# A two-layer attention and expert kernel: another order of its pieces, and zero products placed in that order

## The chip, the cores and the metric

The kernel runs on the 8 cores of one Trainium2 chip. Each core holds two of the 16 batch rows, and no core talks to another. The metric is the device time in microseconds (us) of the slowest core.

## What is computed

Two transformer layers run one after the other on `x` of 16 x 128 x 128 (batch, token, feature). Cut to what matters:

```
t2 = mha(x, x, x);      x = layernorm(x + t2)            # layer 0
t2 = mha(x, mem, mem);  x = layernorm(x + t2)
x  = layernorm(x + moe(x))     # 8 experts of 512 hidden units, ReLU, top 2
xn = rmsnorm(x);  h = x + mha(xn, xn, xn, mask)          # layer 1
hn = rmsnorm(h);  h = h + mha(hn, enc, enc, mask2)
hn = rmsnorm(h);  out = h + moe(hn)  # 8 experts and a shared one, SiLU
```

`mha` has 16 heads of 8 features: softmax(q k / sqrt(8)) v, then an output matrix.

## The kernel before

Each core works through four attention stages (`st` 0 to 3: self and cross attention of layer 0, then of layer 1) and two expert blocks (`l` 0 and 1), for its two batch rows `b` 0 and 1. The work is cut into small pieces, and the string `ORDER` lists all of them once, as `name.b.stage.part`. Every engine walks the same string in its own program and executes the pieces that it has a part in. So `ORDER` sets the order of the instructions on TensorE, ScalarE, VectorE and GpSimd. Semaphores carry the dependences; every engine executes strictly in its order, so a piece that waits holds all that stand behind it. SyncE's queue of loads is written by hand and does not depend on `ORDER`.

The pieces that matter here, for one `b` and stage: `kproj` and `qproj` (L351, L369) project keys, values and queries. `kh`, `qh`, `qf` on ScalarE (L625, L641) round them, `ab`, `va`, `qa`, `ka` on VectorE (L744 to L781) split them, `kc`, `ql`, `kb` on GpSimd do the rest of the splitting. `s1` (L382, four parts) makes scores whose maximum over the keys `mx` (L783) takes; `nm`, `nt`, `sc`, `sd` bring that shift back to the matmul's operand; `s2` (L436, four parts) makes shifted scores, `ex` (L664) their exponentials, `av` (L474) the weighted values, `ot0` and `ot1` copy them out, `tk` (L486) turns them token-major. `nr`, `hb`, `at`, `op`, `rs`, `pw`, `yn`, `fm`, `ns` are normalisation, output matrix, residual, norm and the turn back to feature-major. In the expert blocks `h` (L518) is the first product, `hr` and `hs` its activation, `y` (L534) the second, `ad` adds it up. `ib` (L621) is a copy of the identity matrix to bf16 on ScalarE; it waits for the load `CV[:, N_COLS:]` (semaphore `const_in`). `masks` (L906 on) turns the integer masks `MI` into addends on VectorE; only stages 2 and 3 need them.

TensorE also multiplies zeros. `keep_clock(bank, n)` (L345) issues `n` matmuls of 128x512 bf16 zeros into a bank that is free at that time. Six such products stand ahead of everything (`WARM_UP`). The others are tied to real pieces: 4 and 3 ahead of the first `s1`, 3 ahead of `s1.b.st.0`, 2 ahead of `s2.b.st.0` and 3 ahead of `fm.b.st`, in stages 0 and 1, for both `b`. That makes 36 besides the first six.

Of the kernel before, what the change touches and what calls it, by code (L numbers as in the profile page):

```python
# [96 lines left out]
mx.1.0.1 ot1.0.0 s1.1.0.3 nm.1.0.0 tk.0.0 mx.1.0.2 nt.1.0.0 kproj.0.1 sc.1.0.0 sd.1.0.0 nr.0.0
s2.1.0.0 kh.0.1 mx.1.0.3 hb.0.0 at.0.0 nm.1.0.1 ex.1.0.0 nt.1.0.1 op.0.0 sd.1.0.1 sc.1.0.1
av.1.0.0 rs.0.0 s2.1.0.1 s2.1.0.2 ex.1.0.1 ab.0.1 pw.0.0 ex.1.0.2 va.0.1 s2.1.0.3 kc.0.1 yn.0.0
fm.0.0 ex.1.0.3 av.1.0.1 av.1.0.2 ns.0.0 ot0.1.0 av.1.0.3 qproj.0.1 ot1.1.0 af.0.0 tk.1.0 qh.0.1  # L100
qf.0.1 kb.0.1 qa.0.1 nr.1.0 s1.0.1.0 s1.0.1.1 ql.0.1 mx.0.1.0 s1.0.1.2 hb.1.0 kproj.1.1 at.1.0
mx.0.1.1 s1.0.1.3 kh.1.1 mx.0.1.2 op.1.0 nm.0.1.0 rs.1.0 nt.0.1.0 sc.0.1.0 sd.0.1.0 pw.1.0
mx.0.1.3 s2.0.1.0 yn.1.0 ex.0.1.0 nm.0.1.1 af.1.0 ab.1.1 fm.1.0 nt.0.1.1 s2.0.1.1 ns.1.0 va.1.1
sc.0.1.1 sd.0.1.1 qproj.1.1 kc.1.1 ex.0.1.1 s2.0.1.2 qh.1.1 s2.0.1.3 ex.0.1.2 qa.1.1 av.0.1.0
av.0.1.1 ex.0.1.3 kb.1.1 av.0.1.2 ot0.0.1 qf.1.1 s1.1.1.0 av.0.1.3 mx.1.1.0 s1.1.1.1 ot1.0.1
s1.1.1.2 ql.1.1 mx.1.1.1 tk.0.1 nm.1.1.0 s1.1.1.3 nr.0.1 nt.1.1.0 sd.1.1.0 sc.1.1.0 hb.0.1
mx.1.1.2 s2.1.1.0 at.0.1 mx.1.1.3 op.0.1 ex.1.1.0 nm.1.1.1 rs.0.1 s2.1.1.1 av.1.1.0 ex.1.1.1
nt.1.1.1 sd.1.1.1 pw.0.1 sc.1.1.1 av.1.1.1 yn.0.1 ot0.1.1 af.0.1 fm.0.1 s2.1.1.2 ns.0.1 s2.1.1.3
ex.1.1.2 lg.0.0 h.0.0.0 ex.1.1.3 rank.0.0 av.1.1.2 hr.0.0.0 av.1.1.3 h.0.0.1 le.0.0 ot1.1.1
y.0.0.0 gates.0.0 masks.0 gt.0.0 tk.1.1 gc.0.0 hr.0.0.1 b2.0.0 h.0.0.2 h.0.0.3 ad.0.0.0 hr.0.0.2  # L110
xb.0.0 nr.1.1 y.0.0.1 hb.1.1 y.0.0.2 ad.0.0.1 at.1.1 hr.0.0.3 op.1.1 h.0.0.4 rs.1.1 y.0.0.3
hr.0.0.4 ad.0.0.2 pw.1.1 h.0.0.5 ad.0.0.3 yn.1.1 h.0.0.6 af.1.1 hr.0.0.5 y.0.0.4 y.0.0.5 ad.0.0.4
hr.0.0.6 fm.1.1 h.0.0.7 ad.0.0.5 ns.1.1 lg.1.0 y.0.0.6 hr.0.0.7 rank.1.0 h.1.0.0 ad.0.0.6 y.0.0.7
hr.1.0.0 h.1.0.1 ad.0.0.7 le.1.0 j1.0 y.1.0.0 hr.1.0.1 gates.1.0 pw.0.2 j2.0 gt.1.0 h.1.0.2 gc.1.0
b2.1.0 hr.1.0.2 h.1.0.3 ad.1.0.0 pw.0.3 xb.1.0 yn.0.2 y.1.0.1 fm.0.2 y.1.0.2 ad.1.0.1 hr.1.0.3
h.1.0.4 ad.1.0.2 ns.0.2 kproj.0.2 hr.1.0.4 qproj.0.2 y.1.0.3 kh.0.2 qh.0.2 ab.0.2 qf.0.2 y.1.0.4
va.0.2 kc.0.2 qa.0.2 ad.1.0.3 h.1.0.5 ad.1.0.4 ql.0.2 ka.0.2 h.1.0.6 hr.1.0.5 s1.0.2.0 kb.0.2
hr.1.0.6 s1.0.2.1 mx.0.2.0 h.1.0.7 mx.0.2.1 y.1.0.5 nm.0.2.0 nt.0.2.0 s1.0.2.2 ad.1.0.5 hr.1.0.7
sd.0.2.0 s1.0.2.3 mx.0.2.2 y.1.0.6 sc.0.2.0 mx.0.2.3 y.1.0.7 nm.0.2.1 ad.1.0.6 s2.0.2.0 ad.1.0.7
j1.1 nt.0.2.1 s2.0.2.1 ex.0.2.0 sd.0.2.1 sc.0.2.1 pw.1.2 av.0.2.0 ex.0.2.1 s2.0.2.2 j2.1 s2.0.2.3  # L120
ex.0.2.2 mz.0.2 ex.0.2.3 av.0.2.1 pw.1.3 av.0.2.2 ot0.0.2 av.0.2.3 yn.1.2 cw.0.2 ot1.0.2 fm.1.2
ns.1.2 tk.0.2 kproj.1.2 nr.0.2 qproj.1.2 kh.1.2 hb.0.2 qh.1.2 kproj.0.3 ab.1.2 at.0.2 ka.1.2
kc.1.2 op.0.2 kh.0.3 qa.1.2 qf.1.2 va.1.2 kb.1.2 rs.0.2 s1.1.2.0 s1.1.2.1 mx.1.2.0 pw.0.4 ql.1.2
mx.1.2.1 yn.0.3 nm.1.2.0 fm.0.3 s1.1.2.2 ab.0.3 ns.0.3 s1.1.2.3 va.0.3 kc.0.3 mx.1.2.2 nt.1.2.0
qproj.0.3 sc.1.2.0 sd.1.2.0 mx.1.2.3 qh.0.3 s2.1.2.0 qf.0.3 qa.0.3 s2.1.2.1 kb.0.3 ex.1.2.0
nm.1.2.1 s1.0.3.0 ex.1.2.1 nt.1.2.1 av.1.2.0 ql.0.3 sd.1.2.1 sc.1.2.1 s1.0.3.1 mx.0.3.0 s2.1.2.2
# [1062 lines left out]
```

## Time and profile before

| what | value |
|---|---|
| median of 3 runs | 161.33 us (161.31 to 161.62) |
| the profiled execution's own time | 160.65 us |
| its span on the slowest core, core 6 | 158.9 us |
| spans of the 8 cores | 155.9 to 158.9 us |
| busy: PE, DVE, ACT, POOL | 145.9, 104.5, 76.4, 48.6 us |

The span runs from a core's first instruction to its last. PE is TensorE, DVE VectorE, ACT ScalarE, POOL GpSimd. The profiled execution's own time is 1.75 us more than its longest span, and 0.68 us less than the median. Busy shares are averages over stretches with different limits; the stretches are told apart below. Zeros count as busy.

### The profile page before, as it was taken

What the parts mean: (1) busy time and instruction counts of PE and PEld (TensorE: products, weight loads), DVE (VectorE), ACT (ScalarE), POOL (GpSimd) and SP (SyncE); (2) the same over time, 40 slices, a digit from 0 to 9 for tenths busy, and PEclk for the clock granted to TensorE, in tenths of its full rate; (3) what the DMA queues carried; (4) which work ended last, traced back from release to release, by engine and by line L of the source; (5) the groups of instructions that cost most, each with busy time, mean ns of one, the idle gap of its engine ahead of it and who ended that gap; (6) DMA issues with size and microseconds to landing.
All of it is one profiled execution on the core that took longest, in us unless ns stands there. A gap on an engine that the chain in (4) does not pass through costs nothing.

```text
span 158.9 us, 3414 instructions; the slowest of 8 cores (155.9 to 158.9 us)
## 1 busy us (share of the span) xinstructions
PE 145.9 (92%) x1218; PEld 120.0 (76%) x1218; DVE 104.5 (66%) x320; ACT 76.4 (48%) x209; POOL 48.6 (31%) x94
## 2 busy tenths in 40 slices
...
DMA packets 7088, 12.42 MB, mean 78 GB/s; under 512 B 920, under 2 KB 2080, under 8 KB 7072
## 3 DMA queue, kind: packets, MB, share of 16 engines
...
q10 hardware_dynamic: 288, 0.08, 0.2%
q14 instruction: 6, 0.05, 0.1%
HBM read 12.07 MB, written 0.13 MB: 77 GB/s over the span
## 4 chain that ended last, share of the span: by engine, by line
PE 79%; DVE 12%; issue 3%; DMA 2%; ACT 1%
PE SC L530 20%; PE TB L550 10%; PE OB L550 9%; DVE MX L786 6%; PE SC L468 5%; PE SC L470 4%; PE OB L481 3%; PE TB L378 3%; PE SC L409 3%; PE SC L465 3%; PE SC L363 2%; DMA XF<-x_feat 2%; PE TB L493 2%; PE TB L348 2%; PE SC L348 2%
## 5 line engine op out<-in xcount | busy, mean ns | idle before, releaser
L1087 POOL TENSOR_TENSOR RD<-RE,EXPN 128x1 f32<-128x1 f32 x12 | 6.6, 550 | 61.3 <-DVE RE L857 34.9
L666 ACT ACTIVATE PT<-SC 128x512 f32<-128x512 f32 x32 | 18.7, 597 | 12.8 <-PE SC L470 12.3
L702 ACT ACTIVATE HT<-SC,CV 128x128 f32<-128x128 f32 x64 | 18.1, 368 | 10.7 <-PE SC L530 7.2
L468 PE MATMUL SC<-QA,A 128*128 128x256 f32 x64 | 21.1, 354 | 2.2 <-ACT QB L657 1.0
L786 DVE TENSOR_REDUCE MX<-SC 128x4 f32<-128x512 f32 x24 | 16.1, 686 | 4.1 <-PE SC L409 3.7
L530 PE MATMUL SC<-XT,W1b 128*128 128x128 f32 x144 | 18.2, 276 | 0.1
L530 PEld LDWEIGHTS SC<-XT,W1b 128*128 128x128 f32 x144 | 17.1, 192 | 0.5 <-issue 0.5
L707 ACT ACTIVATE HT<-SC 128x512 f32<-128x512 f32 x18 | 10.5, 597 | 14.3 <-PE TB L550 7.2
L971 DVE SCALAR_TENSOR_TENSOR HT<-HT,SC 128x512 f32<-128x512 f32 x18 | 12.2, 684 | 7.7 <-ACT HT L707 7.5
L530 PE MATMUL SC<-XT,W1a 128*128 128x128 f32 x128 | 16.9, 278 | 0.0
L470 PE MATMUL SC<-QB,KB 128*128 128x256 f32 x64 | 16.6, 283 | 0.0
L468 PEld LDWEIGHTS SC<-QA,A 128*128 128x128 f32 x64 | 12.5, 195 | 4.5 <-issue 2.0
L530 PEld LDWEIGHTS SC<-XT,W1a 128*128 128x128 f32 x128 | 15.4, 192 | 0.6 <-issue 0.2
L1048 POOL TENSOR_SCALAR A<-AB,CV 128x256 fp32r<-128x256 f32 x24 | 11.7, 502 | 10.9 <-DVE AB L753 10.0
L470 PEld LDWEIGHTS SC<-QB,KB 128*128 128x128 f32 x64 | 12.4, 193 | 0.5
L409 PE MATMUL SC<-A,QA 128*128 128x512 f32 x24 | 12.1, 539 | 0.7 <-DVE MX L786 0.3
L780 DVE TENSOR_SCALAR QA<-QH,CV 128x256 fp32r<-128x256 f32 x16 | 9.3, 619 | 3.4 <-ACT QH L646 3.0
L550 PE MATMUL TB<-W2b,HT 128*128 128x128 f32 x80 | 10.6, 277 | 0.0
L550 PEld LDWEIGHTS TB<-W2b,HT 128*128 128x128 f32 x80 | 9.6, 192 | 0.2 <-issue 0.2
L683 ACT ACTIVATE XT<-OB,CV 128x128 f32<-128x128 f32 x10 | 4.0, 405 | 11.3 <-PE OB L511 11.2
L657 ACT ACTIVATE QB<-TB 32x128 fp32r<-32x128 f32 x16 | 4.3, 268 | 10.0 <-PE TB L433 9.5
L988 DVE SCALAR_TENSOR_TENSOR X<-OB,G,X 128x128 f32<-128x128 f32 x16 | 5.5, 349 | 5.4 <-PE OB L550 4.8
...
## 6 DMA issues: line engine op xcount, KB each, us to landing
...
MI<-masks SPq DMA_DIRECT2D x1, 512.0 KB, 10.6
...
```

The source lines that it names most:

```text
L409: pe.matmul(o[:], QA[b][:, a, j, :], A[b][:, a], start=st < 2, stop=True, skip_group_check=True).then_inc(s1[b], 1)
L468: pe.matmul(half, A[b][:, a, 2 * c2 + cc, :], QA[b][:, a], start=st < 2, stop=False, skip_group_check=True)
L470: i = pe.matmul(half, KB[b][:, a, 2 * c2 + cc, :], QB[b][:, a], start=False, stop=True, skip_group_check=True)
L530: i = pe.matmul(SC[x % 2][b][:, c * S:(c + 1) * S], W1[l][:, e, c * 128:(c + 1) * 128], XT[(1, 4)[l]][b][:], start=True, stop=True)
L550: i = pe.matmul(y_bank(b, x), HT[x % 2][b][:, c, :], W2[l][:, e, c, :], start=c == 0, stop=c == HC - 1, skip_group_check=True)
L666: act.activation(PT[b][:, u, :], s2_bank(b, u)[:], ACT.Exp).then_inc(ex[b], 1)
L702: i = act.activation(HT[x % 2][b][:, c, :], SC[x % 2][b][:, c * S:(c + 1) * S], ACT.Relu, bias=B1[:, e, c:c + 1])
L707: act.activation(HT[x % 2][b][:].rearrange("p c t -> p (c t)"), SC[x % 2][b][:], ACT.Tanh, scale=0.5).then_inc(th[b], 1)
L780: i = dve.tensor_scalar(QA[b][:, :, j, :], QH[b][:], col(QM + j), None, ALU.mult)
L786: dve.tensor_reduce(MX[b][:, a, j, :], s1_bank(b, g)[:].rearrange("p (c k) -> p c k", c=CS), AX.X, ALU.max).then_inc(mx[b], 1)
L971: dve.scalar_tensor_tensor(HT[x % 2][b][:].rearrange("p c t -> p (c t)"), HT[x % 2][b][:].rearrange("p c t -> p (c t)"), 1.0, SC[x % 2][b] ...
L1048: i = pool.tensor_scalar(A[b][:, :, c, :], AB[b][:], col(CM + c), 1.0, ALU.mult, ALU.mult)
```

## The change

`ORDER` is replaced as a whole. The set of real pieces is the same. The zero products become pieces of their own: `w0` (4), `w1` (3, waits for `ab`), `w2` (2, waits for the second `mx`), `w3` (3, waits for `nr`) and `w4` (5, no wait). The new list has `w0.0.0`, `w4.0.0`, `w1` for both `b` in stages 0 and 1, `w2.0.0` and `w2.0.1`, `w3.0.0` and `w3.1.0`: 31 products. Gone are the two pairs ahead of `s2.1.0.0` and `s2.1.1.0` and the two threes ahead of `fm.0.1` and `fm.1.1`; new are the five of `w4`.

```diff
 ORDER = """
-kproj.0.0 qproj.0.0 kh.0.0 qproj.1.0 kproj.1.0 qh.0.0 ab.0.0 qf.0.0 va.0.0 kc.0.0 qa.0.0 qh.1.0
...
+w0.0.0 kproj.0.0 va.0.0 qproj.0.0 kproj.1.0 ib.0 kh.0.0 va.1.0 qproj.1.0 qh.0.0 ab.0.0 qh.1.0
...
@@
+            def zeros_first(b):
+
+                keep_clock(OB[b], 4)
+
+            def zeros_keys(b, st):
+
+                pe.wait_ge(ab[b], st + 1)
+                keep_clock(SC[0][b], 3)
+
+            def zeros_shift(b, st):
+
+                pe.wait_ge(mx[b], 4 * st + 2)
+                keep_clock(SC[1][b], 2)
+
+            def zeros_norm(b, st):
+
+                pe.wait_ge(an[b], st + 1)
+                keep_clock(TB[b], 3)
+
+            def zeros_other(b):
+
+                keep_clock(OB[1 - b], 5)
+
@@ scores1
                 if g == 0:
-                    if st == 0 and b == 0:
-                        keep_clock(OB[b], 4)
-                    if st < 2:
-
-                        pe.wait_ge(ab[b], st + 1)
-                        keep_clock(SC[0][b], 3)
-
                     if st % 2 == 0:
@@ scores2
-                if st < 2 and u == 0:
-
-                    pe.wait_ge(mx[b], 4 * st + 2)
-                    keep_clock(SC[1][b], 2)
@@ feature_major
-                if i < 2:
-
-                    pe.wait_ge(an[b], i + 1)
-                    keep_clock(TB[b], 3)
```

What the new string does is seen in the engines' own programs. **TensorE, the start of stage 0.** Before (WARM is the tile of zeros; SC, TB and OB are banks; rows of L409 are `s1`):

```order
L567 MATMUL SC_0<-WARM 128x512 x6
L363 MATMUL SC_0<-XF,WA 128x128 x2
L366 MATMUL SC_0<-WA,XF 128x128
L378 MATMUL TB<-XF,WA 128x128 x4
L363 MATMUL SC_1<-XF,WA 128x128 x2
L366 MATMUL SC_1<-WA,XF 128x128
L348 MATMUL OB<-WARM 128x512 x4
L348 MATMUL SC_0<-WARM 128x512 x3
L409 MATMUL SC_0<-A,QA 128x512 x2
L409 MATMUL OB<-A,QA 128x512
```

And now:

```order
L576 MATMUL SC_0<-WARM 128x512 x6
L349 MATMUL OB<-WARM 128x512 x4
L387 MATMUL SC_0<-XF,WA 128x128 x2
L390 MATMUL SC_0<-WA,XF 128x128
L402 MATMUL TB<-XF,WA 128x128 x2
L387 MATMUL SC_1<-XF,WA 128x128 x2
L390 MATMUL SC_1<-WA,XF 128x128
L402 MATMUL TB<-XF,WA 128x128 x2
L349 MATMUL SC_0<-WARM 128x512 x3
L426 MATMUL SC_0<-A,QA 128x512 x2
```

Four zero products moved from behind the projections to ahead of them, and the second row's query projection from ahead of its keys to behind them. Further on, not shown, `s1.1.0.0` now stands ahead of `s2.0.0.0`, where it stood behind `s2.0.0.3`.

**ScalarE, the same place.** Before:

```order
L617 ACTIVATE CB<-CV 128x2
L633 ACTIVATE KHM<-SC_0,CB,CV 128x128 x2
L646 ACTIVATE QH<-TB,CB 128x128 x2
L646 ACTIVATE QF<-TB,CB 128x128 x2
L646 ACTIVATE QH<-TB,CB 128x128 x2
L646 ACTIVATE QF<-TB,CB 128x128 x2
L633 ACTIVATE KHM<-SC_1,CB,CV 128x128 x2
L657 ACTIVATE QB<-TB 32x128
L623 ACTIVATE IDB<-CV 128x128
```

And now:

```order
L636 ACTIVATE CB<-CV 128x2
L642 ACTIVATE IDB<-CV 128x128
L652 ACTIVATE KHM<-SC_0,CB,CV 128x128 x2
L665 ACTIVATE QH<-TB,CB 128x128 x4
L665 ACTIVATE QF<-TB,CB 128x128 x4
L652 ACTIVATE KHM<-SC_1,CB,CV 128x128 x2
```

The identity copy (`ib`), which waits for the second load of constants, moved from behind the first shift to ahead of the first rounded keys.

**VectorE, stage 1.** The rows now (QA is `qa.1.1`, QB the copies `sd`, MZ, MA and MF the masks, MX the maxima `mx`):

```order
L799 TENSOR_SCALAR QA<-QH,CV 128x2x128 x2
L829 CAST QB<-TB 32x128
L929 TENSOR_SCALAR MZ<-MI 128x256 x2
L930 TENSOR_SCALAR MA<-MI 128x1024
L937 TENSOR_REDUCE MF<-MA 128x2 x2
L941 TENSOR_SCALAR MF<-MF 128x4
L942 TENSOR_SCALAR MF<-MF 128x4
L945 TENSOR_TENSOR MF<-MF 128x4
L805 TENSOR_REDUCE MX<-SC_1 128x4 x2
```

The masks stood behind the first gates of the expert block (`gates.0.0`), and stand now in the middle of stage 1, ahead of the maxima of its second row.

## Rows read from the trace of the kernel before

**Rows 1.** Spans and granted clock of the cores
```profile
core 2: 156.9 us, clock 0.989
...
core 6: 158.9 us, clock 0.989
```
**Rows 2.** Busy time by stretch, core 6: us, PE, PEld, DVE, ACT, POOL, PEclk, DMA, GB/s
```profile
4.00:48.00 44.00, 39.57 (x306) 27.55 (x307) 31.53 (x86) 23.16 (x62) 24.06 (x42) 1.00 0.93 263
48.00:84.00 36.00, 36.00 (x314) 33.91 (x313) 21.03 (x79) 21.13 (x76) 6.40 (x11) 1.00 0.01 2
84.00:118.00 34.00, 29.15 (x242) 20.68 (x241) 26.09 (x79) 15.68 (x39) 15.69 (x27) 0.95 0.00 1
118.00:156.70 38.70, 38.44 (x356) 37.12 (x356) 25.59 (x77) 14.90 (x30) 0.55 (x1) 1.00 0.01 1
```
**Rows 3.** Who TensorE waited for, 84 to 118 us, core 6: total, times, longest
```profile
PE OB L511 <- DVE YN L903: 2.1, 4, 1.1
PE SC L408 <- DVE VA L775: 1.3, 1, 1.3
```
**Rows 4.** Timeline, core 6: start us, duration, engine, line, what, idle before
```profile
2.10 0.43 SPq L320 DMA_DIRECT2D CV<-consts  x1
...
4.30 1.19 PE L363 MATMUL SC<-XF,WA 128*128 128x128 f32 x4 [0.58 <-DMA XF<-x_feat]
...
5.64 0.81 ACT L633 ACTIVATE KHM<-SC,CB,CV 128x128 fp32r<-128x128 f32 x2
...
6.48 0.61 DVE L749 SCALAR_TENSOR_TENSOR AB<-SC,CV,KHM 128x128 fp32r<-128x128 f32 x2 [0.77 <-ACT KHM L633]
...
7.47 0.92 DVE L780 TENSOR_SCALAR QA<-QH,CV 128x256 fp32r<-128x256 f32 x2 [0.18 <-ACT QH L646]
...
8.31 1.07 DVE L765 TENSOR_SCALAR A<-AB,CV 128x256 fp32r<-128x256 f32 x2
...
8.70 1.66 PE L348 MATMUL OB<-WARM 128*128 128x512 bf16 x4
...
10.65 0.82 PE L409 MATMUL SC<-A,QA 128*128 128x512 f32 x2
...
21.05 0.77 SPq L330 DMA_DIRECT2D MI<-masks  x1
```
**Rows 5.** Timeline, core 2, the same place
```profile
3.92 0.83 PE L363 MATMUL SC<-XF,WA 128*128 128x128 f32 x4 [0.20 <-DMA XF<-x_feat]
...
8.86 0.73 PE L409 MATMUL SC<-A,QA 128*128 128x512 f32 x2 [0.64 <-DVE A L765]
```
**Rows 6.** DMA issues, core 6: KB each and us from issue to landing
```profile
MI<-masks SPq DMA_DIRECT2D x1, 512.0 KB, 10.6
...
CV<-consts SPq DMA_DIRECT2D x1, 88.0 KB, 3.9
```
**Rows 7.** The same view, core 2
```profile
CV<-consts SPq DMA_DIRECT2D x1, 88.0 KB, 5.0
```
**Rows 8.** Timeline, core 6: head outputs turned, stage 0, b = 0 and b = 1
```profile
20.77 0.63 PE L493 MATMUL TB<-CV,OT 128*128 128x128 f32 x4
...
28.77 0.63 PE L493 MATMUL TB<-CV,OT 128*128 128x128 f32 x4
```
**Rows 9.** Timeline, core 6: first expert product, and values behind it
```profile
47.19 1.14 PE L530 MATMUL SC<-XT,W1a 128*128 128x128 f32 x8
48.25 0.62 PE L481 MATMUL SC<-PT,VA 128*9 128x128 f32 x16
```
**Rows 10.** Chain that ended last: zeros of stage 1, b = 1
```profile
61.28 0.65 PE TB L348 x3
```
**Rows 11.** Timeline, core 6: masks on VectorE
```profile
50.26 0.49 DVE L910 TENSOR_SCALAR MZ<-MI 128x256 f32<-128x256 int32 x2
...
52.44 0.17 DVE L926 TENSOR_TENSOR MF<-MF 128x4 f32<-128x4 f32 x1
```
**Rows 12.** Instructions that read MI, core 2: ns min/median/max, first and last start
```profile
L910 DVE TENSOR_SCALAR MZ<-MI x2: 286/286/286, 48.5 to 48.7; 128x256 f32<-128x256 int32 x2
```

More of the change, by code:

```diff
@@ L97 @@
[L97 to L126, printed above, removed]
@@ new lines @@
+x0.0 nm.1.0.0 mx.1.0.2 s2.0.0.2 nt.1.0.0 ot0.0.0 s2.0.0.3 ex.0.0.2 sd.1.0.0 sc.1.0.0 mx.1.0.3
+av.0.0.2 ex.0.0.3 s2.1.0.0 nm.1.0.1 av.0.0.3 ex.1.0.0 nt.1.0.1 s2.1.0.1 sd.1.0.1 sc.1.0.1
+av.1.0.0 ot1.0.0 s2.1.0.2 ex.1.0.1 tk.0.0 ex.1.0.2 av.1.0.1 nr.0.0 s2.1.0.3 av.1.0.2 ot0.1.0
+ex.1.0.3 hb.0.0 w3.0.0 at.0.0 av.1.0.3 op.0.0 kproj.0.1 ot1.1.0 rs.0.0 kh.0.1 tk.1.0 kproj.1.1
+va.0.1 pw.0.0 nr.1.0 kh.1.1 yn.0.0 hb.1.0 w3.1.0 ab.0.1 af.0.0 at.1.0 ab.1.1 fm.0.0 op.1.0 ns.0.0
+w1.0.1 va.1.1 kc.0.1 rs.1.0 qproj.0.1 w1.1.1 qh.0.1 qf.0.1 qa.0.1 pw.1.0 ql.0.1 s1.0.1.0 yn.1.0
@@ new lines @@
+fm.1.0 mx.0.1.0 s1.0.1.1 ns.1.0 s1.0.1.2 mx.0.1.1 qproj.1.1 kc.1.1 s1.0.1.3 qf.1.1 w2.0.1
+mx.0.1.2 qh.1.1 nm.0.1.0 mx.0.1.3 nt.0.1.0 sc.0.1.0 sd.0.1.0 nm.0.1.1 kb.0.1 qa.1.1 nt.0.1.1
+sc.0.1.1 sd.0.1.1 s1.1.1.0 masks.0 ql.1.1 s2.0.1.0 s1.1.1.1 ex.0.1.0 s2.0.1.1 s1.1.1.2 ex.0.1.1
+s2.0.1.2 kb.1.1 av.0.1.0 mx.1.1.0 ex.0.1.2 s2.0.1.3 av.0.1.1 af.1.0 ex.0.1.3 s1.1.1.3 mx.1.1.1
+av.0.1.2 ot0.0.1 av.0.1.3 mx.1.1.2 ot1.0.1 nm.1.1.0 tk.0.1 mx.1.1.3 nt.1.1.0 nr.0.1 sc.1.1.0
+nm.1.1.1 sd.1.1.0 hb.0.1 at.0.1 s2.1.1.0 nt.1.1.1 op.0.1 ex.1.1.0 sd.1.1.1 s2.1.1.1 rs.0.1
@@ new lines @@
+ex.1.2.0 ql.0.3 qa.0.3 av.1.2.0 ex.1.2.1 nt.1.2.1 s1.0.3.0 sd.1.2.1 sc.1.2.1 av.1.2.1 mx.0.3.0
+s1.0.3.1 kb.0.3 s2.1.2.2 ot0.1.2 mx.0.3.1 s1.0.3.2 ex.1.2.2 s2.1.2.3 nm.0.3.0 mx.0.3.2 nt.0.3.0
+s1.0.3.3 ex.1.2.3 sd.0.3.0 av.1.2.2 sc.0.3.0 mx.0.3.3 mz.1.2 av.1.2.3 s2.0.3.0 cw.1.2 ot1.1.2
+nm.0.3.1 tk.1.2 ex.0.3.0 kproj.1.3 nr.1.2 kh.1.3 nt.0.3.1 s2.0.3.1 sc.0.3.1 sd.0.3.1 ab.1.3
+hb.1.2 av.0.3.0 ex.0.3.1 va.1.3 s2.0.3.2 kc.1.3 at.1.2 op.1.2 ex.0.3.2 s2.0.3.3 rs.1.2 av.0.3.1
+ex.0.3.3 mz.0.3 av.0.3.2 ot0.0.3 pw.1.4 cw.0.3 av.0.3.3 kb.1.3 yn.1.3 ot1.0.3 fm.1.3 ns.1.3
```

69 lines of the change are left out of this document (46 added, 23 removed).

## The prediction, made before the changed kernel ran

> **What bounds the kernel now.** I read the spans of the cores first, then busy time by stretch, then who TensorE waited for, and then the timeline at the places that the new order changes. Core 6 has the longest span, 158.9 us; core 2 has 156.9 [rows 1]. On core 6 TensorE is full from 48 to 84 us and again from 118 us to the end (36.00 of 36.00 and 38.44 of 38.70 us busy). It has 4.4 us of idle time from 4 to 48 us and 4.85 us from 84 to 118 us [rows 2]. Those two stretches are the attention stages. In the first, zeros count as busy too. So an order can win in three ways: stage 0 and 1 reach the first expert product earlier (now at 47.19 us [rows 9]), stage 2 and 3 leave fewer gaps, or TensorE has less to do in its full stretches. Nothing else counts. VectorE comes nearest to a second bound: 31.53 of 44 us in the first stretch and 26.09 of 34 in the third [rows 2], and the waits of the third stretch are for it (2.1 us for `yn`, 1.3 us for `va`) [rows 3].
>
> **Start of stage 0.** On core 6 the projections start at 4.30 us after 0.58 us of idle time and run at half speed (1.19 us for four); on core 2 the gap is 0.20 us and the same four take 0.83 [rows 4, 5]. Core 6 pays for that with `s1.0.0.0` at 10.65 us against 8.86 us. Its four zeros at 8.70 us (1.66 us, at the 1.2 GHz level) also stand in the way, since `ka.0.0` had ended at 8.31 + 1.07 = 9.38 us [rows 4].
>
> `w0` closes the gap. The four zeros ahead of the projections move their start to 3.7 + 1.66 = 5.4 us at most (six products end near 3.7 us, 0.58 us ahead of 4.30 [rows 4]), and the first keys are ready near 5.4 + 0.8 = 6.2 us. The Trainium skill, "TensorE: Matmul & The Clock Gate", section "What's actually happening", says that half rate is the default, that activity releases it and idle time brings it back. By that rule alone `w0` would be a pure gain on a core like core 6, near 1 us. The rows limit it in another way.
>
> `ib` now stands ahead of `kh.0.0` on ScalarE and waits for the second load of constants. That load is issued at 2.10 us and lands 3.9 us later on core 6, at 6.0 us [rows 4, 6], and 5.0 us later on core 2, at about 7.1 us [rows 7]. The copy itself is a small one; I estimate 0.3 us, and bound it by nothing and by the 0.81 us of `kh` [rows 4], which handles twice its elements. Then, core 6: 6.3 us, `kh` 0.81 to 7.1, `ab` 0.61 to 7.75, `qa` up to 0.92 to 8.6, `ka` 1.07 to 9.65 [rows 4]. `s1.0.0.0` follows at 9.65 instead of 10.65 us: **1.0 us earlier on core 6**. On core 2 the same sum from 7.1 us gives 10.75 instead of 8.86 us: **1.9 us later**. `va.1.0` ahead of `ab.0.0` costs nothing unless the second row's input is late, since ScalarE is later than both.
>
> **Stage 0 and 1 by the new order.** I carried VectorE's, ScalarE's, GpSimd's and TensorE's pieces on from 9.65 us with the durations of the trace. The gist: VectorE works without a gap from `ka.0.0` to about 20 us, because the second row's `qa`, `ab`, `ka` now fill the time in which it waited for the first row's scores. `tk.0.0` comes at 20.7 us, where it stood before (20.77), while `tk.1.0` comes at 23.5 us instead of 28.77 [rows 8]. From there the second row no longer trails by 8 us but by 3.
>
> About half of this lead is given back in stage 1. Both rows' key splitting meets on GpSimd (`kc.0.1`, `ql.0.1`, `kc.1.1`, `kb.0.1` in one chain), so `s2.0.1.0` is ready only near 34 us, as now. And `masks.0` stands ahead of `mx.1.1.0` on VectorE: it costs 52.61 - 50.26 = 2.35 us there [rows 11], where it was covered by full TensorE before. `s1.1.1.3` waits for that maximum, and behind it on TensorE the last values of the first row wait too. Its input lands at 21.05 + 10.6, near 31.7 us [rows 4, 6], ahead of the 34 us at which VectorE arrives, so no wait for the load. The first expert product then comes at 45.4 us on core 6 instead of 47.19 [rows 9]: **1.8 us earlier**. On core 2 it comes at 46.5 us; before it came near 45.4 (its masks start 48.5 against 50.26 us, 1.76 earlier than core 6's [rows 11, 12]): **1.1 us later**. My sum by counts few of the small delays between engines; up to 1 us on top is possible, on all cores.
>
> **Work taken out of the full stretch.** The three zeros of `fm.1.1` stood in it at 61.28 us and took 0.65 us on the chain [rows 10]; they are gone. `av.1.1.2` and `av.1.1.3` (0.44 of the 0.62 us shown; the rest is drain) stood behind the first expert product [rows 9] and now stand ahead of it, which is counted in the 45.4 us. Together **1.1 us**, with hardly a doubt while TensorE is full there. The other removed zeros (7) and the five of `w4` lie in gaps of stages 0 and 1; at 0.22 us each they are within the hand sum.
>
> **Stages 2 and 3.** `va.1.2` goes ahead of `ab.1.2`, so the first scores of the second row are released some 0.3 us earlier; `s1.1.2.2` goes ahead of `fm.0.3` and no longer stands behind the wait of 1.1 us for `yn.0.3` [rows 3]. In stage 3 `ab.1.3` and `kc.1.3` come earlier, and `qa.1.3` no longer stands between them and the residual of the first row. I take **0.8 us** for all of it: the 0.3 us, and half of the 1.1 us, as the other half comes back as a wait for the second row's maxima. The ends are nothing and 2 us (the two waits together, less what the same chain asks for again).
>
> **The sum.** Core 6: 158.9 - 1.8 - 1.1 - 0.8 = 155.2 us. Core 2: 156.9 + 1.1 - 1.1 - 0.8 = 156.1 us. The cores between them, whose first scores and constants lie between these two, come out from 155 to 156 by the same arithmetic. So the slowest core gains less than core 6 does, as the spread at the start is cut off from above. I take 156.1 and add 0.6 us for the delays that the hand sum leaves out: a span of 156.7 us, that is 2.2 us less than now. With the 1.75 us around the span this profiled execution would have 158.45 us. The median of the runs is 0.68 us over the profiled execution, and I keep that distance: **159.1 us**.
>
> **Rivals.** (a) *The clock.* The third stretch has a mean granted clock of 0.95 [rows 2]: 34 x 0.05 x 2 = 3.4 us of it at 1.2 GHz, in which 1.7 us worth of work is done. With four groups of zeros gone from stages 0 and 1 one more such episode can open there and cost 1.7 us: 160.8 us. For it: the gaps around `fm.0.1` and `s2.1.1.0` lose their filler. Against: the two rows' products now alternate and fill them. The first stretch of core 6 stands at 1.00 with 4.4 us of idle time, which speaks against it too. The page of the Trainium skill named above would make this rival the rule wherever TensorE stays idle long enough.
>
> (b) *VectorE is the bound of stage 1*, and this ends slower. If the pairing of the rows recovers none of VectorE's 12.5 us of idle time between 4 and 48 us, because its waits are latencies of the chain and not of the order, the masks' 2.35 us come on top in full: core 6 gets 158.9 + 2.35 - 1.1 - 0.8 = 159.4 us span, 161.8 us by the same distances. It decides from the point at which less than 2 us of that idle time is recovered. Against it: the second row's wait for its turn, 8 us at `tk`, is plainly order.
>
> (c) *The late identity copy cancels the rest.* Core 2's 1.9 us at the start become the rule on the slowest core, and stage 2 and 3 give nothing: 156.9 + 1.9 - 1.1 is 157.7, with the 0.6 of small delays 158.3 us span, 160.7 us; with a lesser gain in pairing it is 161.3 us, no change.
>
> (d) *The hand sum holds without the 0.6 us, and stages 2 and 3 give 2 us:* 156.1 - 1.2 = 154.9 us span, 157.3 us.
>
> **Chances.** Forecast 0.50. (a) 0.18. (b) 0.13. (c) 0.12, of which a third is no change or worse. (d) 0.07. Faster by over 0.2% (0.32 us, about what a measurement of this kernel can tell from no change) is then 0.50 + 0.18 + 0.08 + 0.07, less 0.05 for the upper end of (a): 0.78. Within 0.2%: 0.07. Slower: 0.15. The range runs from 157.3 us, case (d), to 161.5 us, which takes in (a), (c) and a part of (b) and leaves out its worst.
>
> **What would show it.** In the new profile the projections start near 5 us at full clock on every core, with `s1.0.0.0` between 9.5 and 11 us and ScalarE idle before the identity copy; spans of the cores lie closer together; `tk.1.0` comes near 23.5 us; the masks run near 34 us; the first expert product comes at 45 to 47 us; no zeros remain after it. The prediction is wrong if the first expert product comes later than 47 us on most cores, if the granted clock falls in stages 0 and 1, or if TensorE has gaps within the expert blocks, above all in the last 14 us, which now hold nearly only the second row's experts.

## The result, and the profile after

The kernel became slower: 166.8 us in the median (166.18 us at the lowest) against 161.3 us, a ratio of 1.0345 with a 95% interval of 1.0257 to 1.0433. Forecast were 159.1 us, with a range up to 161.5 us. The profiled execution took 166.82 us. A fourth execution took 182.7 us, with two cores at a granted clock of 0.82, and is left out of the ratio. All eight spans grew; the spans of the cores after (before: [rows 1]):

```profile
core 2: 162.1 us, clock 1.000
...
core 5: 164.7 us, clock 0.968
core 6: 163.3 us, clock 0.990
```

Core 2 has full clock throughout, and still lost 5.2 us. So the clock is not the main cause. Busy time by stretch on core 6 answers [rows 2] (us, PE, PEld, DVE, ACT, POOL, PEclk, DMA, GB/s):

```profile
4.00:48.00 44.00, 35.72 (x290) 23.01 (x288) 33.33 (x88) 21.82 (x60) 23.41 (x40) 1.00 0.91 263
48.00:84.00 36.00, 35.63 (x314) 33.59 (x307) 19.44 (x71) 22.19 (x78) 7.37 (x14) 1.00 0.01 2
84.00:118.00 34.00, 29.73 (x247) 20.45 (x245) 25.28 (x75) 15.50 (x40) 13.46 (x23) 0.95 0.01 1
```

TensorE does less work from 4 to 48 us (35.72 against 39.57 us), and has 8.3 us of idle time there instead of 4.4. VectorE is busier, 33.33 against 31.53 us. Over the whole span VectorE has 107.3 to 107.7 us of busy time on the eight cores, against 103.2 to 105.2 before, from the same 320 instructions.

Where the time went is best seen from pieces that both orders have. These are starts in the profiled executions, medians over the 8 cores, in us. `h.0.0.0` is the first product of the first expert block (`l` = 0), and the piece that TensorE works toward in stages 0 and 1:

| | first score | first product, l = 0 | last product of l = 0 | `s2.0.2.0` | `h.0.1.0` | last product |
|---|---|---|---|---|---|---|
| before | 8.9 | 45.5 | 81.4 | 81.5 | 116.25 | 154.45 |
| the change | 10.0 | 50.5 | 85.3 | 85.4 | 121.4 | 160.35 |
| stretch by stretch | +1.1 | +3.9 | -1.1 | 0 | +1.25 | +0.75 |

The sum is 5.9 us: 7.0 us are lost and 1.1 us won back in the expert block. Of the 7.0 us, 5.0 stand in stages 0 and 1. (Four of the expectations below call the fourth piece `s1.0.2.0` or the first score of stage 2. The starts that they use are those of `s2.0.2.0`, the first shifted score; `s1.0.2.0` itself starts at 76.0 us before and 78.9 us in the change, inside the expert block.) On core 2 by itself, where no clock disturbs, the same stretch reads, for the pieces of the **first row** of the batch:

| core 2, us | `s1.0.0.0` | `tk.0.0` | `s1.0.1.0` | `tk.0.1` | first product | `tk.1.0` |
|---|---|---|---|---|---|---|
| before | 8.86 | 18.96 | 28.43 | 38.81 | 45.39 | 26.97 |
| the change | 9.83 | 21.87 | 31.19 | 43.23 | 49.94 | 25.99 |

The second row's `tk.1.0` came 1 us earlier, and the first row's everything later: 1.0 us at the start, 1.8 us from there to `s1.0.1.0`, 1.7 us from there to `tk.0.1`. The start first (start us, duration, engine, line, what, idle before), core 2:

```profile
5.17 0.61 PE L387 MATMUL SC<-XF,WA 128*128 128x128 f32 x4
...
6.71 0.31 ACT L642 ACTIVATE IDB<-CV 128x128 bf16<-128x128 f32 x1 [1.18 <-DMA CV<-consts]
6.92 0.79 ACT L652 ACTIVATE KHM<-SC,CB,CV 128x128 fp32r<-128x128 f32 x2
...
9.83 0.73 PE L426 MATMUL SC<-A,QA 128*128 128x512 f32 x2 [0.59 <-DVE A L784]
```

The projections run at full rate, and ScalarE waits 1.18 us for the constants, both as forecast. Core 7 alone still had its first four at 1.06 us instead of 0.61, and the latest first score, at 10.35 us. Then VectorE in stage 0, after:

```profile
9.69 1.08 DVE L799 TENSOR_SCALAR QA<-QH,CV 128x256 fp32r<-128x256 f32 x2
10.69 0.68 DVE L805 TENSOR_REDUCE MX<-SC 128x4 f32<-128x512 f32 x1
11.29 0.60 DVE L768 SCALAR_TENSOR_TENSOR AB<-SC,CV,KHM 128x128 fp32r<-128x128 f32 x2
11.81 0.68 DVE L805 TENSOR_REDUCE MX<-SC 128x4 f32<-128x512 f32 x1
12.40 0.84 DVE L784 TENSOR_SCALAR A<-AB,CV 128x256 fp32r<-128x256 f32 x2
...
13.95 0.30 DVE L829 CAST QB<-TB 32x128 fp32r<-32x128 f32 x1
14.28 1.29 DVE L805 TENSOR_REDUCE MX<-SC 128x4 f32<-128x512 f32 x2
...
16.95 0.30 DVE L829 CAST QB<-TB 32x128 fp32r<-32x128 f32 x1
```

and before, the same core:

```profile
9.39 1.29 DVE L786 TENSOR_REDUCE MX<-SC 128x4 f32<-128x512 f32 x2 [0.59 <-PE SC L409]
...
12.06 0.30 DVE L810 CAST QB<-TB 32x128 fp32r<-32x128 f32 x1
...
14.88 0.30 DVE L810 CAST QB<-TB 32x128 fp32r<-32x128 f32 x1
```

`QB` is `sd`, the copy for which the first row's shifted scores wait. `QA`, `AB` and `A` between its maxima belong to the second row, and so does one of the two maxima at 14.28. The two copies come 3.2 and 6.0 us behind the first score before, and 4.1 and 7.1 us after. Stage 1, after, on core 2, first GpSimd, then TensorE, then VectorE:

```profile
32.82 1.83 POOL L1067 TENSOR_SCALAR A<-AB,CV 128x256 fp32r<-128x256 f32 x4
34.62 1.04 POOL L1088 TENSOR_SCALAR KB<-A 64x1024 fp32r<-64x1024 f32 x1
...
36.45 1.03 POOL L1079 TENSOR_SCALAR QB<-QL,CV 64x256 fp32r<-64x256 f32 x2
37.46 1.07 POOL L1088 TENSOR_SCALAR KB<-A 64x1024 fp32r<-64x1024 f32 x1
```
```profile
35.75 0.33 PE L450 MATMUL TB<-CV,NM 128*128 128x128 f32 x1 [1.14 <-DVE NM L813]
36.87 0.47 PE L426 MATMUL SC<-A,QA 128*128 128x512 f32 x1 [0.80 <-issue]
37.17 0.29 PE L481 MATMUL SC<-QA,A 128*128 128x256 f32 x1
...
41.57 0.50 PE L426 MATMUL SC<-A,QA 128*128 128x512 f32 x1 [0.90 <-DVE MX L805]
...
43.23 0.52 PE L506 MATMUL TB<-CV,OT 128*128 128x128 f32 x3 [0.59 <-ACT OT L690]
```
```profile
35.59 1.17 DVE L799 TENSOR_SCALAR QA<-QH,CV 128x256 fp32r<-128x256 f32 x2
...
37.13 1.55 DVE L929 TENSOR_SCALAR MZ<-MI 128x256 f32<-128x256 int32 x2
38.60 0.94 DVE L930 TENSOR_SCALAR MA<-MI 128x1024 bf16<-128x1024 int32 x1
...
40.63 0.17 DVE L945 TENSOR_TENSOR MF<-MF 128x4 f32<-128x4 f32 x1
```

The first row's `kb.0.1` (34.62) stands behind the second row's `kc.1.1`; the second row's `s1.1.1.0` (36.87), which needs `qa.1.1` (35.59), stands ahead of the first row's `s2.0.1.0` (37.17); and the masks hold `mx.1.1.0`, for which `s1.1.1.3` waits at 41.57, with the first row's last values behind it. From `s1.0.1.0` to `s2.0.1.0` core 2 took 3.87 us before and 5.98 us now. The masks start at 37.13 us, and their load is in time, as forecast; but they take 3.7 us instead of 2.35 [rows 11].

### The profile page after: what moved, and what is told of

Its sections match the earlier page's. It is cut to its first block, busy times and chain, and to the rows that moved or that the text cites. A ratio compares the mean times of both kernels' runs of the same rounds, so it can differ in the third digit from the quotient of the medians.

```text
span 164.7 us, 3404 instructions; the slowest of 8 cores (161.9 to 164.7 us)
## 1 busy us (share of the span) xinstructions
PE 148.1 (90%) x1213; PEld 118.2 (72%) x1213; DVE 107.7 (65%) x320; ACT 76.7 (47%) x209; POOL 49.0 (30%) x94
## 4 chain that ended last, share of the span: by engine, by line
PE 74%; DVE 13%; ACT 3%; DMA 3%; issue 3%; POOL 2%; SPq 1%; POOLq 0%; ACTq 0%
PE SC L539 18%; PE TB L559 10%; PE OB L559 8%; PE SC L481 6%; PE SC L483 5%; PE SC L426 4%; PE OB L494 3%; DMA CV<-consts 3%; PE SC L478 3%; DVE MX L805 3%; PE SC L494 2%; PE TB L506 2%; DVE A L784 2%; PE SC L425 2%; DVE QA L799 2%
## 5 line engine op out<-in xcount | busy, mean ns | idle before, releaser
L685 ACT ACTIVATE PT<-SC 128x512 f32<-128x512 f32 x32 | 19.2, 599 | 16.5 <-PE SC L483 16.2
L539 PE MATMUL SC<-XT,W1b 128*128 128x128 f32 x144 | 19.4, 279 | 0.0
L539 PEld LDWEIGHTS SC<-XT,W1b 128*128 128x128 f32 x144 | 17.7, 194 | 0.6 <-issue 0.6
L483 PE MATMUL SC<-QB,KB 128*128 128x256 f32 x64 | 17.2, 289 | 0.0
L426 PE MATMUL SC<-A,QA 128*128 128x512 f32 x24 | 14.1, 603 | 2.4 <-issue 0.8
L1007 DVE SCALAR_TENSOR_TENSOR X<-TB,G,X 128x128 f32<-128x128 f32 x16 | 5.6, 349 | 5.8 <-PE TB L559 5.7
L426 PEld LDWEIGHTS SC<-A,QA 128*128 128x128 f32 x24 | 5.3, 223 | 4.7 <-POOL A L1067 1.2
```

The lines of the kernel that those rows point to most:

```text
L426: pe.matmul(o[:], QA[b][:, a, j, :], A[b][:, a], start=st < 2, stop=True, skip_group_check=True).then_inc(s1[b], 1)
L483: i = pe.matmul(half, KB[b][:, a, 2 * c2 + cc, :], QB[b][:, a], start=False, stop=True, skip_group_check=True)
L539: i = pe.matmul(SC[x % 2][b][:, c * S:(c + 1) * S], W1[l][:, e, c * 128:(c + 1) * 128], XT[(1, 4)[l]][b][:], start=True, stop=True)
L685: act.activation(PT[b][:, u, :], s2_bank(b, u)[:], ACT.Exp).then_inc(ex[b], 1)
L1007: dve.scalar_tensor_tensor(X[b][:], y_bank(b, x), share, X[b][:], ALU.mult, ALU.add)\
```

## The experiments

Each is timed beside the kernel before on the same chip; ratios are to that kernel, with 95% intervals. The change's ratio is 1.0345. A point is 0.01 of that ratio, 1.6 us.

**Which half.** `ORDER` was cut at `ns.0.2`, the first row's last piece ahead of stage 2: new in front and old behind, and the reverse.

> The change's order up to the end of ns.0.2 (stages 0 and 1 and most of the first expert block), the order and no zeros of before behind it. Theory 1 (most is lost ahead of the first expert product: the medians over the cores put it at 50.5 us against 45.5 before, with 1.1 us won back in the expert block): 3.9 us slower than before, about 165.2 us. Theory 2 (each half loses about the same, as a new order shifts everything a little): about 164 us. The clock theory (single half-speed episodes on the slowest core): scattered cores, no steady difference.

> The order and zeros of before up to the end of ns.0.2, the change's order behind it. Theory 1: 2.0 us slower than before (1.25 us more from the first score of stage 2 to the first product of the second expert block, 0.75 us more behind it, medians over the cores), about 163.3 us, and the sum of this and the other half is the whole. Theory 2: about 164 us. If the prediction's 0.8 us in stages 2 and 3 is there when stage 1 does not disturb it, 160.5 us.

Measured: 1.0175 (1.0119 to 1.0232), 163.25 us, and 1.0184 (1.0122 to 1.0246), 163.58 us. The halves add up to the change, and neither gains. By these times the first half lost 2.8 us and not the 3.9 of theory 1, and the halves are equal, as theory 2 had it. In the profiled executions the last product came 3.5 us later in the first kernel and 2.4 us in the second, medians of the cores.

**One part of the change undone.** Masks back behind `gates.0.0`; identity copy back to where the old order has it; the 36 zeros tied to their pieces again, with the new order of all else.

```diff
-... sd.0.1.1 s1.1.1.0 masks.0 ql.1.1 ...
+... sd.0.1.1 s1.1.1.0 ql.1.1 ... gates.0.0 masks.0 ...
@@ the second kernel
-kproj.1.0 ib.0 kh.0.0 ...
+kproj.1.0 kh.0.0 ... ib.0 ... sd.0.0.0 ...
```

> The change with one piece moved: masks.0 stands again behind gates.0.0. It held VectorE for 3.5 us in stage 1, ahead of the maximum that releases s1.1.1.3. Theory A (the masks sit on the path in full): 3.5 us faster than the change, 163.3 us. Theory B (VectorE is behind for other reasons and catches up): 1 us or less. My prediction's size of 2.35 us: 164.4 us.

> The change with one piece moved: ib.0 stands again behind sc.0.0.0. The first keys are then rounded some 0.9 us earlier (ScalarE waited 1.18 us for the constants on core 2). Theory (the late identity copy delays all of stages 0 and 1 rigidly): 0.9 us faster than the change, 165.9 us. Rival (the lead is lost again in waits of stage 1, or ScalarE then waits for the products behind the zeros): within 0.3 us of the change.

> The change's order of real pieces, with all 36 zero products tied to their pieces as before. Theory (zeros fill gaps, their place matters little): within 0.5 us of the change, 166.5 us. Clock theory (the four missing groups cost half-speed episodes on the slowest core): 1.5 us faster, 165.2 us. Rival (the zeros stand in the first row's chain at fm.0.0 and the query projection, 0.8 us): slower or faster by as much as the old ties spare or add there.

Measured: masks back 1.0445 (1.039 to 1.05), not faster, with a clock that fell on four cores (below); identity copy back 1.0345 (1.0286 to 1.0404), nothing; zeros tied 1.0498 (1.0415 to 1.0581), slower still. So the places of the zeros are a gain inside a losing order, and the identity copy did not set the time. Its trace shows why: ScalarE no longer waits, and on core 2 the first score came at 8.9 us instead of 9.83. But in the median of the cores it came at 9.9 (10.0 in the change), since VectorE now waits for the next thing, the second row's `va.1.0`, which also stands ahead of the first row's `ab.0.0` and ended behind `kh.0.0` on all eight cores. Core 7 of that kernel:

```profile
7.85 0.29 DVE L793 COPY VA<-SC 128x128 f32<-128x128 f32 x1 [1.79 <-PE SC L389]
8.17 0.61 DVE L767 SCALAR_TENSOR_TENSOR AB<-SC,CV,KHM 128x128 fp32r<-128x128 f32 x2
```

**Stage 0 and stage 1 apart.** Both with old order behind stage 1 and the old zeros.

> The order of before up to the first score of stage 1 (s1.0.1.0), the change's order from there to the end of ns.0.2 but with the masks at their old place, the order of before behind it; zeros tied to their pieces as before. Theory (the first row's chain through stage 0 was made longer by the second row's pieces, 1.9 us from the first score to tk.0.0, and that, with the late start, is most of the loss): first expert product within 1 us of before, 161.5 us. Rival (stage 1's new order loses as much by itself): 163 us.

> The change's order up to s1.0.1.0, the order of before behind it; zeros tied as before. Theory: the 2.8 us by which s1.0.1.0 came later on core 2 stay to the end, about 163.3 us. Rival (the lead of the second row is worth something with the old stage 1): 162 us or less.

Measured: 1.0328 (1.0261 to 1.0394) and 1.0298 (1.022 to 1.0377). My theory of that time, that stage 0 alone carried the loss, fell with the first. But the two can't be read as the price of each stage: they sum to 6.3 points, where both stages new, with the new zeros and the expert block's gain of 1.1 us, lost 1.75. The old zeros are in them, and so is the seam between two orders. In the first of them `s1.0.1.0` came 11.5 us behind `tk.0.0`, against 9.5 before and 9.3 in the change. What each stage's order costs is shown by the later runs.

**Only the second row's splitting early.** The kernel before, with `kh.1.0`, `qa.1.0`, `ab.1.0` and `ka.1.0` where the change has them.

> The kernel before with four pieces of the second row moved ahead in stage 0, as the change has them: kh.1.0 and qa.1.0 ahead of the first score, ab.1.0 behind mx.0.0.0, ka.1.0 behind mx.0.0.1. VectorE then does 2.5 us of the second row's work ahead of the first row's shift. Theory (the first row's chain is what counts): nearly all of it delays the first expert product, 2 us slower than before, 163 us. Rival (VectorE waited there anyway, so it is free): within 0.5 us of before.

Measured: 1.0049 (0.9997 to 1.0101), 161.94 us, that is 0.8 us, with an interval from nothing to 1.6. The 2 us that I had put on those three pieces of VectorE are not theirs where nothing else of the second row follows them.

**The masks alone, in the old order.**

> The kernel before, with masks.0 ahead of mx.1.1.0 in stage 1 and nothing else moved. By the prediction's term the masks cost 2.35 us there: 163.0 us. If VectorE beside GpSimd makes them 3.7 us, as in the change: 164.4 us. If VectorE's idle time in stage 1 takes them in, or only the first row's chain counts: 161 us, as before.

Measured: 1.0151 (1.0099 to 1.0202), that is 2.4 us, the size of the prediction's term. The masks took 2.7 us there. On the three cores that kept full clock from 36 to 48 us the first product came 2.2 us later behind `tk.0.1` than before (8.75 against 6.58 us); on the five that fell to 0.86, 2.7 to 3.2. In the trace the same wait stands (core 3):

```profile
41.02 0.50 PE L425 MATMUL SC<-A,QA 128*128 128x512 f32 x1 [1.57 <-DVE MX L804]
```

**Stage 1 put right inside the change**, without and with the masks back:

```diff
-kc.1.1 ... nm.0.1.1 kb.0.1 qa.1.1 nt.0.1.1 sc.0.1.1 sd.0.1.1 s1.1.1.0 masks.0 ql.1.1 s2.0.1.0 s1.1.1.1 ex.0.1.0 s2.0.1.1
+kb.0.1 kc.1.1 ... nm.0.1.1 nt.0.1.1 sc.0.1.1 sd.0.1.1 qa.1.1 masks.0 ql.1.1 s2.0.1.0 ex.0.1.0 s2.0.1.1 s1.1.1.0 s1.1.1.1
```

> The change with stage 1 put right where the first row's chain stood behind the second row's: kb.0.1 ahead of kc.1.1 on GpSimd, qa.1.1 behind sd.0.1.1 on VectorE, s1.1.1.0 and s1.1.1.1 behind s2.0.1.1 on TensorE. The change takes 166.8 us; its s2.0.1.0 comes 6.0 us behind s1.0.1.0, 3.9 us in the kernel before. Theory (the first row's chain alone sets the first expert product, and its three late pieces cost stage 1 about 2 us): s2.0.1.0 near 35.3 us instead of 37.2, first expert product near 48.7 instead of 50.5, 165.0 us. Rival (the work on VectorE beside GpSimd is the bound, whatever its order): first product at 50 us or later, 166.5 to 167 us.

> The same as the one before, and masks.0 behind gates.0.0 as in the kernel before. Theory (in stage 1 the masks hold the second row's maxima and so the first row's last values): another 1.5 us, first product near 47.3 us, 163.5 us. Rival (as with the masks alone moved back, the time is not given on): first product within 0.5 us of the kernel with the masks early, and the same time.

Measured: 1.0353 (1.028 to 1.0426), no gain, and 1.0206 (1.0148 to 1.0265), 164.19 us, 1.4 points less than the change. On cores at full clock the stretch from `s1.0.1.0` to `tk.0.1` is 12.04 us in the change, 11.05 us with the masks back, 11.10 us with the first row ahead, and 10.08 us with both; before it was 10.38 us. So the two faults cost 1 us each, and together they are the whole loss of stage 1. Each repair alone gave its 1 us on the cores at full clock and nothing in the time. The rows of the clock, from one profiled execution of each kernel, offer the reason. With the first row ahead, 36 to 48 us, cores 3 and 5:

```profile
36.00:48.00 12.00, 9.78 (x76) 6.89 (x75) 8.56 (x25) 4.77 (x10) 4.33 (x7) 0.75 0.71 227
...
36.00:48.00 12.00, 9.50 (x94) 6.76 (x94) 9.45 (x28) 5.64 (x12) 5.14 (x8) 1.00 0.79 257
```

A clock of 0.75 is half of those 12 us at 1.2 GHz. Core 3 has its first product 41.6 us behind its first score, core 5 39.2. Five cores of eight fell there in this kernel (0.75 to 0.86), four with the masks back alone, four in the change itself (0.86), none before. The slowest core sets the time, so what a repair gave the cores at full clock the others lost. With both repairs at once no core fell in that stretch (1.00 on all eight), and the first product came at 48.2 us in the median, from 50.5.

**The new zeros in the old order.** No real piece is moved:

```diff
-kproj.0.0 ... kh.1.0 w0.0.0 w1.0.0 s1.0.0.0 ... s1.0.0.3 kb.0.0 ... w2.1.0 ... w3.0.1 fm.0.1 ... w3.1.1 fm.1.1
+w0.0.0 kproj.0.0 ... kh.1.0 w1.0.0 s1.0.0.0 ... s1.0.0.3 w4.0.0 kb.0.0 ... fm.0.1 ... fm.1.1
```

> The kernel before with the change's zeros and no real piece moved: w0 ahead of the projections, w4 behind s1.0.0.3, w2 of the second row and w3 of both rows in stage 1 left out (31 products besides the first six, 36 before). Theory (full rate for the projections on the late cores, 0.65 us of zeros gone from the full stretch): the first score of the late cores 0.5 to 1 us earlier, 0.65 us less in the expert block, 159.6 to 160.2 us, faster than before. Rival (without the fillers the granted clock falls in stage 1 more often): 161 to 162.5 us, with mean clocks below 0.98 on several cores.

Measured: **0.9915 (0.9879 to 0.9951), 159.4 us**, faster than both kernels. The first score of the slowest core comes at 9.5 us instead of 10.7, the expert block is 35.2 us long instead of 35.9, which is the 0.65 us of [rows 10], and the granted clock was 1.00 on every core from 4 to 48 us. Its spans lie between 155.7 and 157.2 us, where they reached 158.9. In the medians of the cores only the 0.65 us show: the first product comes at 45.7 us (45.5 before). The rest goes with the narrower spread at the start, 8.4 to 9.5 us for the first score instead of 8.3 to 10.7. Which of the moved zeros does it was not tried apart.

**Stage 0 once more, now with the new zeros.** The change's order up to `s1.0.1.0`, and the kernel just told behind it; then the same with the second row's scores and maxima behind the first row's shifted scores; then with the first row's last copy and its turn ahead:

```diff
-... av.0.0.3 ex.1.0.0 nt.1.0.1 s2.1.0.1 sd.1.0.1 sc.1.0.1 av.1.0.0 ot1.0.0 s2.1.0.2 ex.1.0.1 tk.0.0
+... av.0.0.3 ot1.0.0 ex.1.0.0 nt.1.0.1 s2.1.0.1 tk.0.0 sd.1.0.1 sc.1.0.1 av.1.0.0 s2.1.0.2 ex.1.0.1
```

> The change's order up to s1.0.1.0 (stage 0), the old order behind it, with the new zeros on both sides: beside e12_old_new_zeros (159.4 us) it differs in the order of stage 0 alone. Theory (second-row pieces stand between those of the first row, which alone sets the first expert product): tk.0.0 12 us behind the first score instead of 10.1, the first expert product at 48.2 us instead of 45.7, 161.9 us. Rival (the loss seen with the old zeros' places, 166.1 us, came from the clock): first product below 46.7 us and less than 160.5 us.

> e13_stage0_alone with the second row's four first scores of stage 0 (s1.1.0.0 to s1.1.0.3), its maxima mx.1.0.0 to mx.1.0.2, nm.1.0.0, nt.1.0.0 and the zeros w1.1.0 behind s2.0.0.3. qa.1.0, ab.1.0 and ka.1.0 stay where the change has them. Theory (those scores and maxima hold the first row's second shift and its shifted scores): tk.0.0 11 us behind the first score instead of 12, first product 1 us earlier than in e13_stage0_alone, 1 us less. Rival (the splitting pieces on VectorE are the whole of it): within 0.3 us of e13_stage0_alone.

> e13_stage0_alone with ot1.0.0 directly behind av.0.0.3 and tk.0.0 directly behind s2.1.0.1 (in the change the second row's exponentials, values and shifted scores stand ahead of both). Nothing else is moved. Theory (the first row's chain waits in the queues behind pieces of the second row that are ready no earlier): tk.0.0 1.0 us earlier than the 12.05 us behind the first score, first product 1 us earlier (47.3 us in the median of the cores), 161.9 us or 1 us less than e13_stage0_alone. Rival (something later, such as op.0.0 or the second row, takes the place of the wait): first product within 0.3 us of e13_stage0_alone.

Measured: stage 0 alone 1.009 (1.0054 to 1.0127) against 0.9915 without it, so its order costs 1.75 points, 2.8 us; the first product stands at 48.3 us in the median against 45.7, as expected. Moving the second row's scores behind made it worse, 1.0175: `tk.0.0` came 14.4 us behind the first score, not 11. The second row was later, and `tk.0.0` stands behind its shifted scores. Moving the turn ahead, 1.0155 (1.0081 to 1.0229), brought `tk.0.0` to 11.07 us behind the first score (12.05 without), as the theory had it, and gave nothing on: `hb.0.0`, which stands behind more products of the second row, began 13.98 us behind the first score (13.93 without), `op.0.0` 15.23 us (15.17), and the first product stayed (48.05 us). So the order of stage 0 is shown to cost 2.8 us, and neither of the two pieces moved alone gives it back. My reading is that the first row stands behind the second at each of its steps, so that a repair of one only moves its wait to the next. No run puts all of them right at once, as was done for stage 1.

**Stages 2 and 3 alone**, on the fastest order; then `kh.0.3` and `qf.1.2` behind `at.0.2`; and, in the fastest order itself, only the step that I had counted as a gain, `s1.1.2.2` ahead of `yn.0.3` and `fm.0.3`.

> e12_old_new_zeros up to ns.0.2, then the change's order up to h.0.1.0 (stages 2 and 3), then the old order. Theory (stages 2 and 3 lose by themselves, the last expert block by its own order): 1.2 us more between s1.0.2.0 and h.0.1.0, nothing in the last block, 160.6 us. Rival by the prediction's step (0.8 us gained there, and the loss came from what stood before or behind): 158.6 us.

> e15_stages23_new with kh.0.3 and qf.1.2 behind at.0.2 on ScalarE. Theory (the first row's at.0.2 stands 0.65 us behind two second pieces there, and its op.0.2, rs.0.2 and yn.0.3 with it): s1.0.2.0 to h.0.1.0 0.6 us shorter than in e15_stages23_new, 0.6 us less. Rival (the second row's chain sets the end of stage 3): no shorter.

> e12_old_new_zeros with the one step that the prediction took for a gain in stage 2: s1.1.2.2 ahead of yn.0.3 and fm.0.3, no longer behind the wait of 1.1 us for yn.0.3. By the prediction 0.5 us less between s1.0.2.0 and h.0.1.0 (34.75 us in e12_old_new_zeros) and 0.5 us less in all. Rival (it only puts a wait for the second row's maxima in that place): within 0.2 us of e12_old_new_zeros.

Measured: 1.0013 (0.9984 to 1.0042), that is 1.6 us slower than without the new stages; 1.0008 (0.9979 to 1.0037), the same within the interval; and 0.9911 (0.9875 to 0.9947), no gain. In the last trace (core 5 of both) TensorE's waits for `yn` from 80 to 120 us fell from 2.1 to 1.7 us, and those for `sd` rose from 0.2 to 0.5: the step only exchanged waits. For the first, TensorE on core 4:

```profile
87.96 0.61 PE L401 MATMUL TB<-XT,WA 128*128 128x128 f32 x4
88.40 0.61 PE L386 MATMUL SC<-CF,WA 128*128 128x128 f32 x4
88.85 0.39 PE L389 MATMUL SC<-WA,CF 128*128 128x128 f32 x2
89.07 0.27 PE L510 MATMUL OB<-CV,AN 128*128 128x128 f32 x1
```

and without it, core 2 of the fastest kernel:

```profile
87.06 0.61 PE L401 MATMUL TB<-XT,WA 128*128 128x128 f32 x4
87.51 0.27 PE L510 MATMUL OB<-CV,AN 128*128 128x128 f32 x1
87.62 0.61 PE L386 MATMUL SC<-CF,WA 128*128 128x128 f32 x4
```

The new order puts `kproj.0.3`, a projection nobody waits for yet, ahead of the first row's `hb.0.2`, for which the last step of `nr.0.2` had ended at 88.21 us on core 4: 0.7 us on its chain. It is the same pattern again, and on TensorE, not on ScalarE, where I had looked: with the two pieces behind `at.0.2`, `hb.0.2` still came 2.44 us behind `tk.0.2`, against 1.75. From `s2.0.2.0` to `h.0.1.0` the medians are 34.75 us apart (fastest order), 36.3 and 35.85. Order and clock both have a part in it. From 82 to 117.5 us the granted clock was 1.00 on five cores of the fastest kernel, on one with the new stages, and on three with the two pieces behind; these cores took 34.2 us (34.7 on one), 35.6 us, and 35.3 us. The others, 0.6 to 1.4 us longer, were three, seven and five. So at full clock the new stages cost 1.35 us, and `kproj.0.3` explains half of it at most. No run moves it back, so this cause is read from the trace and not shown.

## Why the prediction was wrong

**The step that failed** is "The first expert product then comes at 45.4 us on core 6", with its 46.5 us for core 2: the sum over stages 0 and 1. Measured were 50.3 and 49.94 us. On core 6 the sum and the trace part step by step: `s1.0.0.0` at 9.65 forecast and 10.18 measured, `tk.0.0` at 20.7 and 22.23, `s2.0.1.0` at 34 and 37.53, the first product at 45.4 and 50.31. So the start missed 0.5 us, the rest of stage 0 1.0, the stretch to `s2.0.1.0` 2.0, and the last one 1.4.

- *It priced the wrong row.* I took the second row's lead (`tk.1.0` at 23.5 instead of 28.77) for progress. It came, by less (26.35 on core 6; 25.99 on core 2, 26.97 before), and the second row trails by 4.1 us instead of 8.0. That was worth nothing to the first expert product, which waits for the first row alone. I had put `tk.0.0` at 20.7 us, "where it stood before", since core 6's was late; core 2 went from 18.96 to 21.87. The queues that I walked do put the second row's pieces ahead of the first row's. I compared with the one core that had had a slow start: before, core 6's four zeros at 8.70 us took 1.66 us, and 1.03 on every other core.
- *A wait in stage 1 was put at nothing.* `kb.0.1` I had named in the GpSimd chain, with "only near 34 us, as now" for `s2.0.1.0`. It came 2.1 us later behind `s1.0.1.0` than before, behind `kc.1.1`, `qa.1.1` and `s1.1.1.0`. With the masks' wait, which I had seen, the first row's chain from `s1.0.1.0` to `tk.0.1` lost 1.7 us, and both faults undone give it back.
- *Durations were taken from rows where the engine ran alone.* The masks were put at 2.35 us and took 3.7 in the change: `MZ` took 1.55 us beside GpSimd's `QB` and `KB` instead of 0.49 with GpSimd idle. Still, this term is not what made the sum too short. Alone in the old order the masks cost 2.4 us in time, and in the change taking them out shortened the first row's chain by 1.0 us at full clock, less than the 2.35.

**The start.** On core 2 predicted 1.9 us later, measured 1.0; on core 6 predicted 1.0 us earlier, measured 0.5 (10.18 us). The mechanism was right for these two, since ScalarE's copy held the first keys on both. The sizes were off: the copy began at 6.71 us on core 2, not at 7.1, and at 7.06 us on core 6, not at 6.0, and `qa.0.0` took 0.61 us where I had allowed 0.92. Wrong was "`va.1.0` ahead of `ab.0.0` costs nothing unless the second row's input is late": without the copy it is what every core waits for, and in the change itself it set core 7's first score, the latest. Two faults stand side by side here too. What `w0` gives without them is seen in the fastest kernel, where core 6's first score came at 8.52 us, 2.1 us earlier, and core 2's at 9.04, 0.2 us later.

**The expert block.** Predicted 1.1 us less, measured 1.1 us less (34.8 against 35.9 us). The 0.65 us of zeros reappear alone in the fastest kernel.

**Stages 2 and 3.** Predicted 0.8 us less, measured 1.25 us more. The step that failed there is half of the wait for `yn.0.3`, counted as a gain; made alone, it gave nothing. A cost that I had not seen stands in the trace, `hb.0.2` behind `kproj.0.3`, again a first-row piece behind one without haste. It is 0.7 us, and no run undoes it; the rest of the loss stays open.

**The last expert block**, which I had not given a term, cost 0.75 us. In the chain after, core 2 (start us, us, what):

```profile
128.72 0.34 PE SC L494 x8
129.06 1.09 PE OB L559 x8
130.15 0.34 PE SC L494 x8
130.48 1.09 PE SC L539 x8
131.57 0.44 PE TB L506 x4
132.01 0.89 PE SC L539 x8
```

and before, the same pieces of core 2:

```profile
122.21 0.51 PE SC L481 x16
122.72 1.09 PE TB L550 x8
```

A group of eight products takes 0.89 us here, and 1.09 us behind `av` (L494, stationary of 9 columns). Before, `av.1.3.2` and `av.1.3.3` stood together and paid that once. The two pairs of now are 2.86 us, against 0.51 + 1.09 + 0.89 = 2.49, so this explains 0.4 of the 0.75 us. The rest is not traced to a piece. With the old order of this block behind the new stages 2 and 3 it took 38.25 us, as before; with the new order behind the old stages 0 and 1 it took 38.95.

**The rivals.** (b) had the sign and a part of the mechanism: VectorE as the bound, the masks on top in full, 161.8 us. From 4 to 48 us VectorE did 1.8 us more on core 6, the masks' 3.7 us included, so less of its other work was done by 48 us than before: none of its idle time was recovered, which is the rival's condition. What it left out is the queue's order. With the first row ahead and the masks back, stage 1 lost nothing, with the same other work on VectorE. I had given it 0.13 and too low a price. (a) was there too: the clock fell on four cores from 36 to 48 us. The change's core 1 and core 2 in that stretch:

```profile
36.00:48.00 12.00, 9.77 (x81) 7.16 (x82) 10.10 (x27) 5.11 (x11) 4.03 (x7) 0.86 0.75 253
...
36.00:48.00 12.00, 8.97 (x91) 6.32 (x91) 9.71 (x27) 5.56 (x12) 4.23 (x7) 1.00 0.57 190
```

That fall adds 0.4 us to the cores that it hits: 12.4 to 12.5 us from `s1.0.1.0` to `tk.0.1`, 12.04 on the others. Cores 0 and 5 had fallen once more, to 0.76 and 0.74 from 12 to 16 us, and reached `tk.0.0` 0.7 to 0.8 us later behind their first score than core 2. None of this is the cause of what core 2 lost. (c) fell: putting the identity copy back changed the time by nothing, and stages 0 and 1 had no gain for it to cancel.
